# A fused attention and expert block: weight rows and positions laid out x first, large transfers split, group copies one batch later, routing steps moved into an attention

## The diff under test

The windows are stored straight into `windows` as [dx half, channel, x, taps], without the DRAM-to-DRAM rearrangement; the positions in `qkv` and the rows of a group are ordered x first, channel outermost. `store_conv_in` and `load_agg` are issued one kind at a time with groups served between. The copy of a group out of PSUM stands one batch later in the loop of the key and value copies. The last two turns of x1 in mixed second halves have banks of their own and don't wait. `place` is split in `place` and `slots`, and for images 0 and 1 `place`, `slots` and `publish` are done one by one after the first three steps of the numerators' loop in place of ahead of it.

```
--- before.py
+++ after.py
@@ -63,9 +63,7 @@
     dw_order = nc.dram_tensor("dw_order", [3, C, KS * KS], F32, kind="Internal").ap()
     pw_turned = nc.dram_tensor("pw_turned", [DIM, 3 * C], F32, kind="Internal").ap()
     pw_order = nc.dram_tensor("pw_order", [3, C, DIM], F32, kind="Internal").ap()
-    windows = nc.dram_tensor("windows", [3 * HEADS, 2 * PT * DIM * TW * BW], F32, kind="Internal").ap()
-
-    band_dram = nc.dram_tensor("band_dram", [2 * PT, 3 * C, TW * BW], F32, kind="Internal").ap()
+    windows = nc.dram_tensor("windows", [2, 3 * C, PT, TW * BW], F32, kind="Internal").ap()
 
     with ExitStack() as ctx:
         def sb(name, shape, dt=F32):
@@ -221,7 +219,9 @@
 
             two, j = n // 3, n % 3
             y0, z0 = 1 - 2 * two // PT // 2, 1 - 2 * two % PT // 2
-            return qkv[:, j, 2 * two:2 * two + 2].rearrange("p s (y x) -> p s y x", x=GO)[:, :, y0:y0 + GA, z0:z0 + GA]
+            at_x = 2 * two % PT
+            pair = qkv[:, j].rearrange("p (x y) n -> p y x n", y=PT)[:, 2 * two // PT, at_x:at_x + 2]
+            return pair.rearrange("p s (y x) -> p s y x", x=GO)[:, :, y0:y0 + GA, z0:z0 + GA]
 
         def qkv_made(n):
 
@@ -234,7 +234,7 @@
             if half == 1:
                 return agg[:, j, pos].rearrange("p (y x) -> p y x", x=GA)
             y, z = PT - 1 - pos // PT + PADW, PT - 1 - pos % PT + PADW
-            g = qkv[:, j, (y % PT) * PT + z % PT].rearrange("p (y x) -> p y x", x=GO)
+            g = qkv[:, j, (z % PT) * PT + y % PT].rearrange("p (y x) -> p y x", x=GO)
             return g[:, y // PT:y // PT + GA, z // PT:z // PT + GA]
 
         def token_block(half, j, n):
@@ -276,7 +276,7 @@
 
         def x1_bank(b, n):
 
-            return 4 if mixed(1, b) else 2 + 2 * (n % 2)
+            return {NB - 2: 2, NB - 1: 6}.get(n, 4) if mixed(1, b) else 2 + 2 * (n % 2)
 
         def rows_bank(b):
 
@@ -334,11 +334,11 @@
             sp.dma_start(rows_dram[E * CAP:].rearrange("(i p) w -> p i w", p=128),
                          pad[:, :].rearrange("p (i w) -> p i w", i=1).broadcast_to([128, IDLE, ROW])).then_inc(sm("idle_stored"), 16)
 
-            def store_conv_in(b):
+            def store_conv_in(b, kinds):
 
                 sp.wait_ge(sm("qkv_act"), (b + 1) * (QKV // 2))
                 sp.wait_ge(sm("qkv_dve"), (b + 1) * (QKV // 2))
-                for j in range(3):
+                for j in kinds:
                     sp.dma_start(conv_in[kind_rows(j), :, bass.ds(b * OG, OG)], qkv[:, j])\
                         .then_inc(sm("conv_in_stored"), 16)
 
@@ -347,12 +347,8 @@
             for s in range(2 * PT):
                 for j in range(3):
                     win = taps[:, j].rearrange("p (y x) -> p y x", y=TW)[:, :, s * DIM:s * DIM + BW]
-                    sp.dma_start(band_dram[s, kind_rows(j)].rearrange("c (y x) -> c y x", y=TW), win)\
+                    sp.dma_start(windows[s // PT, kind_rows(j), s % PT].rearrange("c (y x) -> c y x", y=TW), win)\
                         .then_inc(sm("band_stored"), 16)
-
-            sp.wait_ge(sm("band_stored"), 16 * 2 * PT * 3)
-            sp.dma_start(windows.rearrange("g (s w) -> g s w", s=2 * PT),
-                         band_dram.rearrange("s (g c) w -> g s (c w)", c=DIM)).then_inc(sm("windows_stored"), 16)
             def next_image(b):
 
                 sp.wait_ge(sm("ln_turned"), b * NB + NB)
@@ -361,18 +357,19 @@
 
             with sp.Fori(0, B // 2) as b:
                 next_image(b)
-                store_conv_in(b)
+                store_conv_in(b, range(3))
 
             def window_rows(g, dx):
-                rows = windows[g:g + 1, dx * PT * DIM * TW * BW:(dx + 1) * PT * DIM * TW * BW]
-                return bass.AP(rows.tensor, rows.offset, [[BW, PT], [TW * BW, PT * DIM], [1, 8 * BW]])
+
+                rows = windows[dx, g * DIM:(g + 1) * DIM]
+                return bass.AP(rows.tensor, rows.offset, [[TW * BW, DIM * PT], [BW, PT], [1, 8 * BW]])
 
             def load_group(g):
                 s, own, u = g // GROUPS, g % GROUPS, g % RING
                 for dx in range(2):
 
                     sp.dma_start(band[:, u, dx * 8 * BW:(dx + 1) * 8 * BW], window_rows(own, dx)).then_inc(sm(f"group_in{u}"), 16)
-                sp.dma_start(patch[:, u], conv_in[own * DIM:(own + 1) * DIM, :, 2 * s * OG:2 * (s + 1) * OG].rearrange("i s n -> s i n"))\
+                sp.dma_start(patch[:, u], conv_in[own * DIM:(own + 1) * DIM, :, 2 * s * OG:2 * (s + 1) * OG].rearrange("i s n -> (i s) n"))\
                     .then_inc(sm(f"group_in{u}"), 16)
 
             def load_agg(b, kinds):
@@ -397,34 +394,44 @@
                     sp.wait_ge(sm(f"aggr_stored{u}"), 16 * len(range(u, past, RING)))
 
             next_image(B // 2)
-            sp.wait_ge(sm("windows_stored"), 16)
+            sp.wait_ge(sm("band_stored"), 16 * 2 * PT * 3)
             sp.wait_ge(sm("conv_in_stored"), 16 * 3 * 3)
             for g in range(RING):
                 load_group(g)
             serve(0, 6)
-            store_conv_in(B // 2)
-            serve(6, 30)
-            store_conv_in(B - 1)
-            serve(30, 40)
+            for j in range(3):
+                store_conv_in(B // 2, (j,))
+                serve(6 + j, 7 + j)
+            serve(9, 30)
+            for j in range(3):
+                store_conv_in(B - 1, (j,))
+                serve(30 + j, 31 + j)
+            serve(33, 40)
             sp.wait_ge(sm("kv_done0"), B * batches(0))
             sp.wait_ge(sm("qr_ready"), B * NB)
             sp.wait_ge(sm("conv_in_stored"), 16 * 3 * (B + 1))
             all_stored(2 * HEADS)
-            load_agg(0, (1, 2))
-            serve(40, 50)
+            load_agg(0, (1,))
+            serve(40, 42)
+            load_agg(0, (2,))
+            serve(42, 50)
             all_stored(GROUPS)
             load_agg(0, (0,))
             serve(50, 56)
             pause(sp, sm("kv_done1"), NB)
-            load_agg(1, (1, 2))
-            serve(56, 66)
+            load_agg(1, (1,))
+            serve(56, 59)
+            load_agg(1, (2,))
+            serve(59, 66)
             pause(sp, sm("num_done1"), UNITS)
             load_agg(1, (0,))
             serve(66, 82)
             pause(sp, sm("kv_done1"), 2 * NB)
             all_stored(GROUPS + 2 * HEADS)
-            load_agg(2, (1, 2))
-            serve(82, 96)
+            load_agg(2, (1,))
+            serve(82, 84)
+            load_agg(2, (2,))
+            serve(84, 96)
             pause(sp, sm("num_done1"), 2 * UNITS)
             all_stored(2 * GROUPS)
             load_agg(2, (0,))
@@ -866,7 +873,7 @@
                 def turn(n):
                     pe.wait_ge(sm("x1_added1"), b * NB + n + 1)
                     ring = 1 if mixed(1, b) else 2
-                    if n >= ring:
+                    if n >= ring and not (mixed(1, b) and n >= NB - 2):
                         pe.wait_ge(sm("rows_ready"), b * NB + n + 1 - ring)
                     for q in range(4):
                         at_x = b * TOK + (4 * n + q) * 128
@@ -1017,7 +1024,9 @@
                     nc.scalar.copy(vt[:, n % 2, 0:nq, 0:128],
                                    ps[:, 5 - 2 * (n % 2), 0:128 * nq].rearrange("p (q c) -> p q c", q=nq))\
                         .then_inc(sm(f"vt_ready{half}"), 1)
-                evacuate(1)
+                if n:
+                    evacuate(1)
+            evacuate(1)
             if between:
                 between()
             if half:
@@ -1193,6 +1202,9 @@
                 nc.vector.tensor_copy(vt[:, n % 2, 0:nq, 0:128],
                                       ps[:, 5 - 2 * (n % 2), 0:128 * nq].rearrange("p (q c) -> p q c", q=nq))\
                     .then_inc(sm(f"vt_ready{half}"), 1)
+                if n:
+                    evacuate(1)
+            if half == 0:
                 evacuate(1)
             if half:
                 if between:
@@ -1208,7 +1220,7 @@
                 .then_inc(sm(f"bd_ready{half}"), 1)
             if half:
                 evacuate(3)
-            if later:
+            if later and b == B - 1:
                 for part in later:
                     part()
 
@@ -1231,6 +1243,8 @@
             for n in range(NB):
                 divided(2 * n)
                 divided(2 * n + 1)
+                if later and b < B - 1 and n < len(later):
+                    later[n]()
                 if ahead is not None:
                     ln_stats(dve, ahead, n)
                 if along and n >= 3:
@@ -1355,8 +1369,8 @@
                         last = nc.vector.bn_aggr(mv[:, n % 2, q], st[:, n % 2, q])
                     last.then_inc(sm("mv_ready"), 1)
 
-                select, rank, place, publish = (None,) * 4 if earlier is None else routing(earlier)
-                attention_dve(dve, 1, b, evacuate, None if earlier is None else (select, rank), along=(stats, factors), later=None if earlier is None else (place, publish))
```

(9 more changed lines are left out.)

## The program it belongs to

```
t   = layernorm over channels of x                       # x: 4 images, 128 channels, 64x64
qkv = conv1x1(t)                                         # 384 channels
agg = conv1x1(conv5x5(qkv, depthwise), groups=48)        # 48 groups of 8 channels
q, k, v of 16 heads of qkv and 16 heads of agg, 8 channels each; q, k = relu
kv  = k^T [v, 1];   out = (q kv)[:8] / (q kv)[8]         # linear attention over 4096 tokens
x   = x + batchnorm(conv1x1(out))
t   = layernorm over channels of x, as 16384 tokens
p   = top 2 of 16 experts of softmax(t gate_w + gate_b), renormalised
x   = x + sum over the two of p * (silu(t w1) * (t w2)) w3
```

## The kernel as it stood

| | us |
|---|---|
| median of 3 runs (lowest to highest) | 1722.34 (1722.24 to 1723.26) |
| profiled execution, its own time | 1714.57 |
| its span | 1712.8 |
| TensorE (PE) busy | 1327.4 |
| VectorE (DVE) busy | 671.0 |
| ScalarE (ACT) busy | 599.5 |
| GpSimd (POOL) busy | 582.3 |
| images 0 and 1, first half: until about | 245 |
| stages with groups, from about 245 until about | 960 |
| second halves of images 2 and 3, until about | 1129 |
| routing and table, until about | 1165 |
| expert stage, until about | 1636 |

### Its profile

One profiled execution on the slowest core, in us unless ns is written; L12 is line 12 of the kernel. 1 busy time (PEld: TensorE's weight loads), 2 busy tenths in 40 slices (PEclk: granted clock), 3 DMA queues, 4 the chain that ended last, 5 costly groups with the idle time before them and its releaser, 6 DMA issues.

```text
span 1712.8 us, 28001 instructions
## 1 busy us (share of the span) xinstructions
PE 1327.4 (77%) x7417; PEld 965.9 (56%) x7418; DVE 671.0 (39%) x1896; ACT 599.5 (35%) x1295; POOL 582.3 (34%) x648
## 2 busy tenths in 40 slices
PE   2677869588977887879877878637887889999944
PEld 2364644344444453445444657526787779999922
DVE  3354552025211311332333464664333334444455
ACT  3244442114221121232123344424454445556500
POOL 3222020000000000000076077775777777666610
PEclk9989999899999999999999986867999999999955
DMA  5791524843374757444664441242332323332288
GB/s 61 132 317 50 166 87 132 228 133 98 97 241 137 215 157 224 148 129 135 187 197 141 134 149 48 87 158 79 106 91 84 87 84 91 88 87 84 71 272 316
DMA packets 226504, 236.55 MB, mean 138 GB/s; under 512 B 57337, under 2 KB 191151, under 8 KB 225022
## 3 DMA queue, kind: packets, MB, share of 16 engines
q1 hardware_dynamic: 209534, 201.81, 41.7%
q0 software_dynamic: 16896, 33.86, 5.8%
HBM read 133.28 MB, written 107.94 MB: 141 GB/s over the span
## 4 chain that ended last, share of the span: by engine, by line
PE 57%; DVE 10%; issue 9%; DMA 9%; ACT 7%; POOL 4%; SPq 4%; DVEq 0%; POOLq 0%; ACTq 0%
PE ps L829 18%; PE ps L948 9%; PE ps L842 4%; PE ps L958 4%; PE ps L719 4%; PE ps L753 3%; PE ps L735 3%; POOL expert_out L595 3%; DMA arena<-conv_in 3%; DMA arena<-expert_out 2%; PE ps L705 2%; PE ps L709 2%; SPq L350 2%; PE ps L889 2%; ACT arena L668 2%
## 5 line engine op out<-in xcount | busy, mean ns | idle before, releaser
L582 POOL DMA_INDIRECT rows_dram<-arena x256 | 249.7, 975 | 738.7 <-DVE arena L1436 653.4
L829 PE MATMUL ps<-arena 128*128 128x512 f32 x768 | 375.2, 614 | 40.3 <-DMA arena<-conv_in 40.3
L595 POOL DMA_INDIRECT expert_out<-arena x272 | 268.0, 985 | 115.2 <-issue 96.5
L948 PE MATMUL ps<-arena 128*128 128x128 f32 x2176 | 268.5, 277 | 0.0
L948 PEld LDWEIGHTS ps<-arena 128*128 128x128 f32 x2176 | 255.0, 193 | 1.4 <-issue 0.3
L829 PEld LDWEIGHTS ps<-arena 128*128 128x128 f32 x768 | 139.8, 197 | 163.3 <-issue 120.4
L1165 ACT COPY arena<-arena 128x512 f32 x272 | 168.2, 618 | 60.2 <-DVE arena L1511 27.4
L1524 DVE TENSOR_TENSOR arena<-arena,ps 128x512 f32<-128x512 f32 x136 | 93.6, 688 | 243.1 <-ACT arena L1160 239.3
L958 PE MATMUL ps<-arena 128*128 x1088 | 143.9, 276 | 0.4 <-issue 0.4
L1160 ACT ACTIVATE arena<-ps 128x512 f32<-128x512 f32 x136 | 81.2, 597 | 176.3 <-PE ps L948 176.2
L735 PEld LDWEIGHTS ps<-arena 128*128 128x128 f32 x512 | 80.8, 203 | 98.1 <-DVE arena L1224 54.1
(11 more groups left out here) (160 smaller groups left out, 1576.5 us busy)
## 6 DMA issues: line engine op xcount, KB each, us to landing
conv_in<-arena SPq DMA_DIRECT2D x12, 2312.0 KB, 21.1
arena<-conv_in SPq DMA_DIRECT2D x96, 289.0 KB
arena<-windows SPq DMA_DIRECT2D x192, 128.0 KB
conv_out<-arena SPq DMA_DIRECT2D x96, 256.0 KB, 5.5
arena<-conv_out SPq DMA_DIRECT2D x12, 2048.0 KB, 11.7
arena<-rows_dram SPq DMA_DIRECT2D x272, 65.0 KB
arena<-expert_out SPq DMA_DIRECT2D x32, 512.0 KB, 6.0
arena<-in_x_dram SPq DMA_DIRECT2D x4, 2048.0 KB, 8.0
```

The source lines that it names most:

```text
L582: nc.gpsimd.indirect_dma_start(rows_dram[:, :], bass.IndirectOffsetOnAxis(ap=slot[:, b % 2, k, t:t + 1], axis=0), tokrows[:, b % 2, t], No ...
L595: nc.gpsimd.indirect_dma_start(expert_out[:, :], bass.IndirectOffsetOnAxis(ap=xrow[:, u, k, C:C + 1].bitcast(I32), axis=0), yr[:, u % YRIN ...
L829: product = nc.tensor.matmul(ps[:, g % 2, :], band[:, u, (2 * dx + dy) * PT * BW:(2 * dx + dy + 1) * PT * BW], grid[:, :, dy:dy + GA, dx:d ...
L948: last = nc.tensor.matmul(ps[:, 2 * (u % 2) + n // 2, at_col:at_col + 128], w_up[:, u % 2, k, n * 128:(n + 1) * 128], xt[:, u % 2, k], sta ...
```

## Timing with the edit

The kernel now needs 5.8% less time.

| | us |
|---|---|
| before, median of 4 runs (lowest to highest) | 1722.29 (1718.96 to 1723.26) |
| after, median of 4 runs (lowest to highest) | 1622.94 (1616.59 to 1623.79) |
| ratio, 95% interval | 0.9418 (0.9391 to 0.9445) |
| profiled execution after, its own time and its span | 1623.79 and 1622.0 |

The change takes off about 99 us, 5.8%; the forecast was 1660 us with a range from 1638 to 1688. The profiled executions are single ones: the one of the kernel before took 1714.57 us, 7.7 us less than its median, so the two spans differ by 90.8 us only.

The account below looks back on a forecast made before the run. The prediction took TensorE, with its waits, to bound the kernel up to the end of the second image's second attention. It summed 1722 - 35 (transfers) - 25 (copies) - 7 (banks, numerators) + 5 (given back) = 1660 us, range 1638 to 1688.

Parts of the forecast that it names:

- The bound: From the weights to the end of the second image's second attention, TensorE binds the kernel and loses time where it waits.
- The x-first layout I take as neutral: Order of positions and rows in the group stages: no effect on time, also for dropping the rearranging transfer.
- banks and numerators: Two spare banks for the last x1 turns and the numerators' waits for VectorE, 39.8 us in 24: about 7 us back.
- What is given back: Near the expert stage's start, later publication and two images' sends in a row: about 5 us lost.
- Copies, 25 us: TensorE waits 47.3 us for key and value copies standing behind a group's copy; about 25 us come back.
- Transfers, 30 + 5 us: Group loads queued behind large transfers: about 30 of 40.3 us of TensorE idling back, some 5 us from group stores.
- The sum: Whole kernel: 1722 - 35 - 25 - 7 + 5 = 1660 us.
- The other side: New row order lands group loads later than the ring covers: 0.9 us on 96 groups, 1746 us; chance of slower 0.04.

## Afterwards

### Why the prediction was wrong: the layout was not neutral, and banks with routing steps were worth more than their waits

The kernel became 99 us faster (ratio 0.9418, 0.9391 to 0.9445; 1722 to 1623 us); the forecast was 1660 us, 62 us faster, and its range ended at 1638. The main cause of the outcome is that TensorE idles less in the group stages, where the 96 group convolutions run between the attentions' products and where all of the gain lies: they took 669.0 us and take 572.7 us, and of the 96.3 us that went 80.0 were idle time of TensorE and 16.3 busy time. The gain has four parts of like size. Taken back one at a time from the kernel after, the layout cost 30.5 us, the placing of routing steps together with the two spare PSUM banks for the last x1 turns (transposes of the finished rows) 27.0 us, the splitting of large transfers 23.1 us and the order of copies 22.7 us, 103 us together. Two of these are known against each other to some 7 us only, so which is the largest is not shown.

- **The bound.** That TensorE's waits in those stages set the time was right. Its waits for the copies of keys and values, for group loads, for the attention's numerators and for x1 turns fell by 40.0 + 23.1 + 4.1 + 14.4 = 81.6 us there, and its idle time by 80.0 us.
- **The step that failed: "The x-first layout I take as neutral".** It was priced at 0, with no row behind it, and is worth 30.5 us. What it brings in the group stages is mostly the shape of the window loads, which bring each group's weights. Before, the access pattern had a dimension of 4 outermost and 32 inside; after, 32 outermost. With only that exchanged in the kernel after (the same bytes of the same region, so that the convolution computes with permuted weights), the group stages took 598.1 us for 572.7, about as long as with the whole old layout (599.4); TensorE's waits for group loads went from 17.2 to 34.5 us (35.7 with the old layout); the median from issue to landing of a group's store went from 3.5 to 6.2 us (6.2 with the old layout); and 2304 packets disappeared, 12 for each of the 192 loads. If each DMA engine that a load uses adds one packet, such a load runs on 4 of the 16 engines in place of 16. In time that one exchange cost 17.9 us by the ratios, so some 12 of the 30.5 us are not settled. The Trainium skill, page "DMA: Bandwidth & Descriptors", section "Why a DMA increments its semaphore by 16 and not by 1", gives the rule: the number of engines is the largest one up to 16 that divides the slowest dimension (leaving out those of size 1) of both access patterns. With 128 partitions on the other side that makes 4 engines before and 16 after, and the 12 packets per load in the trace agree. The diff showed both patterns, so this could be read ahead of the run.
- **The second term that was mis-sized: banks and numerators, "about 7 us".** Against 5 us given back it made 2 us net; measured are 27.0 us for the banks and the placing of the routing steps together. The waits that were summed were those of single instructions. The two last x1 turns each stood in a chain through VectorE and ScalarE, 9.8 us from turn to turn with one bank and 5.4 with two. Behind the idle time in that chain TensorE's granted clock was 0.50, and four products that take 1.72 us took 3.41 us. In the second half of image 0, where no routing step stands, the stage from the first numerators to the next half took 101.2 us with one bank and 90.3 us with the change: 10.9 us from the banks alone (one profiled execution each), in one place, more than the 7 us forecast for everything. The same stage of image 1, which has both the banks and the routing steps, was 17.0 us longer with them put back; how much of that is the routing steps no run separates.
- **What is given back: "about 5 us".** Right. The third stretch, up to the first expert product, is 215.9 us for 210.5; with banks and routing steps put back it is 210.6 us. The last step of image 1's publication (the order in which its rows are to be sent) begins 32.2 us after that stretch does, in place of 25.8 us, and GpSimd then sends two images' rows with hardly a pause. The end of its chain in the kernel after:

```profile
1068.25 1.72 POOL rows_dram L589
...
1070.27 2.48 DMA rows_dram<-arena
...
1079.58 0.69 PE ps L940 x2
1080.27 1.92 PE ps L955 x9
```

  Before, the expert stage began behind VectorE's table of tiles, for which ScalarE waited 27.4 us; now it begins behind the sends, for which ScalarE waits 28.9 us.
- **Copies, 25 us.** Right in size. With the copies put back alone the kernel took 1648.5 us, 22.7 us more by the ratio; 39.1 us of waits return and 13.0 us of waits for group loads go. Put alone into the kernel before, the new order gained 29.3 us: 39.6 us of waits went and 15.0 us of waits for group loads came.
- **Transfers, 30 + 5 us.** Right in kind and too high: with the large transfers issued whole again the kernel took 23.1 us more, 22.8 of them as waits for group loads. The 5 us counted for the groups' stores do not show: the median from issue to landing of such a store is 3.4 us with whole transfers and 3.5 us with split ones. The split stores still hold the loads up: in a stall of 16.9 us at image 2 TensorE idles 7.9 us, since batches now come every 5.2 us.
- **The sum.** With the measured sizes, 23 for 35, 23 for 25 and 27 for 2 net, the forecast's terms give 73 us; the 26 us that are missing up to 99 fit the layout's 30.5 within the uncertainty.
- **The other side.** That the new order of rows would make loads land later did not happen: TensorE's waits for group loads fell, and the median from issue to landing of a group's store went from 5.5 to 3.5 us.

### What to carry to other kernels

When a diff reorders the dimensions of a transfer, compare the outermost dimension of both access patterns and not only rows and bytes: 4 in place of 32 outermost differed by 2304 packets, by 25 us in the stages that hung on them in one profiled execution, and by 18 us in the timed runs. Price a wait from the chain, from one turn to the next and with the clock of what follows it, and not by the idle time of the one instruction. Where a ring of loads stands behind several parts, the gains are not the sum of their waits: faster batches moved 13 us of waiting from the copies into the ring.

### What the runs showed of the hardware that was not expected

- A load of 128 rows of 1 KB with 4 outermost makes 12 packets fewer than with 32 outermost, at equal bytes, and held the ring up more: TensorE's waits 34.5 for 17.2 us, in 12 places for 5. The group stores on the same queue landed later with it, 6.2 us for 3.5, though their own pattern was the same.
- After 7.15 us in which TensorE worked 2.67 us, the granted clock read 0.50 in the next 6.85 us. The mean clock of the group stages does not follow their idle time: it was 0.95 with 128.7 us idle (before), 0.92 with 104.3 (before with the copies moved alone), 0.99 with 75.7 (after with the copies put back) and 0.98 with 48.7 (after). So the 16.3 us of busy time that went with 0.98 for 0.95 are measured, and what raised the clock is not shown.
